# A relational GNN kernel: the aggregation over four relations as seven half-size block products per relation

**Trace summary.** How to read it: one execution, slowest core, us unless ns; L and a number is a source line. 1 busy time by engine, 2 the same in 40 slices (tenths; PEclk the granted TensorE clock), 3 DMA queues, 4 the chain that set the end, 5 groups by cost and what they waited for, 6 DMA issues and landing times.

```text
span 363.3 us, 4038 instructions
## 1 busy us (share of the span) xinstructions
PE 355.8 (98%) x1515; PEld 218.7 (60%) x1515; DVE 199.3 (55%) x349; ACT 82.2 (23%) x175; POOL 80.9 (22%) x64
## 2 busy tenths in 40 slices
PE   8999999998999999999999999999999999999996
PEld 3459898773488888644444465444555665446542
DVE  5899999998785559743303221035863736221210
ACT  3556663323200000000001004302241641131000
POOL 5000000008799796101010010001210270000000
PEclk9999999999999999999999999999999999999999
DMA  7100005079200000590000181076060000000001
GB/s 242 46 3 3 2 2 218 15 188 369 81 0 2 0 0 2 201 347 2 0 2 0 24 156 53 12 123 97 7 109 2 0 0 3 0 0 2 23 35 58
DMA packets 43828, 22.04 MB, mean 61 GB/s; under 512 B 35552, under 2 KB 36064, under 8 KB 43808
## 3 DMA queue, kind: packets, MB, share of 16 engines
q1 hardware_dynamic: 43280, 20.85, 21.0%
q0 software_dynamic: 240, 0.79, 0.8%
q10 hardware_dynamic: 288, 0.13, 0.1%
HBM read 20.72 MB, written 1.05 MB: 60 GB/s over the span
## 4 chain that ended last, share of the span: by engine, by line
PE 88%; DVE 8%; DMA 1%; ACT 1%; issue 0%; ACTq 0%
PE bank L1247 28%; PE bank L1358 15%; PE bank L1304 13%; PE bank L1477 8%; PE bank L1389 8%; PE bank L601 4%; PE bank L574 4%; PE bank L598 3%; PE bank L1235 2%; DVE h L1049 2%; PE bank L590 2%; DVE lo L1067 1%; DMA bias<-in_edge_type 1%; DVE stats L997 1%; DVE h L1029 1%; DVE adj L1021 1%
## 5 line engine op out<-in xcount | busy, mean ns | idle before, releaser
L1358 PE MATMUL bank<-slots,wall 128*128 128x512 f32 x128 | 55.7, 593 | 0.0
L1358 PEld LDWEIGHTS bank<-slots,wall 128*128 128x128 f32 x128 | 24.0, 190 | 28.7 <-issue 28.7
L1247 PE MATMUL bank<-wall,h_t 128*128 128x512 f32 x64 | 29.0, 594 | 0.5 <-ACT h_t L917 0.5
L1247 PE MATMUL bank<-slots,h_t 128*128 128x512 f32 x64 | 28.7, 594 | 0.8 <-ACT h_t L917 0.8
L1477 PE MATMUL bank<-wall,slots 128*128 128x512 f32 x64 | 28.4, 592 | 0.0
L1247 PE MATMUL bank<-h_t,slots 128*128 128x384 f32 (+2 forms) x96 | 28.0, 451 | 0.0
L601 PE MATMUL bank<-slots 128*128 128x112 bf16 x256 | 27.8, 228 | 0.0
L1389 PE MATMUL bank<-slots 128*128 128x512 f32 x64 | 27.8, 592 | 0.0
L598 PE MATMUL bank<-slots 128*128 128x140 bf16 x128 | 26.3, 242 | 0.0
L1247 PE MATMUL bank<-hi,adj 128*128 128x512 f32 x64 | 25.8, 404 | 0.2
L1247 PE MATMUL bank<-lo,adj 128*128 128x512 f32 x64 | 25.0, 391 | 0.0
(11 more groups left out here) (191 smaller groups left out, 566.8 us busy)
## 6 DMA issues: line engine op xcount, KB each, us to landing
slots<-in_L_gnn_W_rel SPq DMA_DIRECT2D x4, 1024.0 KB, 10.9
slots<-in_L_gnn_W_ffn SPq DMA_DIRECT2D x2, 2048.0 KB, 12.7
slots<-in_L_gnn_Wl SPq DMA_DIRECT2D x32, 64.0 KB, 2.4
slots<-in_L_gnn_Wr SPq DMA_DIRECT2D x32, 64.0 KB, 2.3
x<-in_x SPq DMA_DIRECT2D x4, 256.0 KB, 6.2
bias<-in_L_gnn_W SPq DMA_DIRECT2D x2, 512.0 KB, 5.6
slots<-in_L_gnn_W_self SPq DMA_DIRECT2D x1, 1024.0 KB, 5.4
bias<-in_L_gnn_b_rel SPq DMA_DIRECT2D x4, 256.0 KB, 9.4
```

The lines of the kernel that those rows point to most:

```text
L1247: ins = pe.matmul(bank, left, right, start=start and i == 0, stop=stop and i == len(pairs) - 1)
L1358: ins = pe.matmul(main[m][:], wall[:, r, s, tile(m)], msg[r][:, s, :], start=(r == 0 and s == 0), stop=(r == R - 1 and s == NT - 1))
```

**Timings so far.**

- median of 3 runs: 364.99 us (364.98 to 365.41)
- profiled execution: 365.1 us, span 363.3 us
- granted TensorE clock: 1.00 of full speed
- PE busy: 355.8 us, 98% of the span
- DVE busy: 199.3 us, 55%
- POOL busy: 80.9 us, 22%
- chain that ended last: PE 88%, DVE 8%
- aggregation, L1358: 15% of that chain
- messages, L1304: 13% of that chain

**Reference program.**

```python
h = jnp.maximum(_layernorm(x), 0.0)
x = x + _L0_gnn_ref(h, ...)          # three hops of diffusion over the graph
h = jnp.maximum(_layernorm(x), 0.0)
x = x + _L1_gnn_ref(h, ...)          # the layer that the change acts on
h = jnp.maximum(_layernorm(x), 0.0)
x = x + _L2_gnn_ref(h, ...)          # GCN
h = jnp.maximum(_layernorm(x), 0.0)
x = x + _L3_gnn_ref(h, ...)          # two SAGE layers

def _L1_gnn_ref(x, ...):             # 512 nodes, 512 features, 4 relations, 16384 edges
    xs = x[src]
    for r in range(4):
        w_r = jnp.where(edge_type == r, edge_weight, 0.0)
        total_msg = total_msg + (xs @ W_rel[r] + b_rel[r]) * w_r[:, None]
    agg = segment_sum(total_msg, dst)
    deg = segment_sum(edge_weight, dst)
    h = x @ W_self + b_self + agg / jnp.maximum(deg, 1.0)[:, None]
    x1 = _layer_norm(x + h, ln1_g, ln1_b)
    ffn = gelu(x1 @ W_ffn1 + b_ffn1) @ W_ffn2 + b_ffn2     # 512 -> 1024 -> 512
    return _layer_norm(x1 + ffn, ln2_g, ln2_b)
```

**Modification.** The aggregation takes the form that the messages have: each relation's 512x512 product becomes seven products of 256-row blocks, summed over the relations in shared halves of banks. It runs in two passes; pass p makes node tiles p and p + 2. The combined blocks of the weight matrices come from VectorE (`sum_weights`, four operations for each relation, between its operations for the messages), and the combined blocks of the messages from GpSimd (`combine_messages`, four for each relation); the degree sums on GpSimd are cut into operations of one tile (`add_weights`). VectorE puts the seven products together. The feed-forward takes the tiles in the order 2, 0, 3, 1, and its first product works on pairs of tiles, 256 nodes wide, in eight steps of two feature tiles. Its weights lie in `spare`, and those of the second product are loaded when the aggregation is done.

```diff
-FILLS = [(what, t) for what in (H_REL, H_FFN, H_GCN, H_SAGE1, H_SAGE2) for t in range(NT)]
+FFN_TILES = [2, 0, 3, 1]
+FILLS = [(what, t) for what in (H_REL, H_FFN, H_GCN, H_SAGE1, H_SAGE2) for t in (FFN_TILES if what == H_FFN else range(NT))]
 B = 32
 QB = P // B
 
...
+        rel_step = b0[:, 0:HALF]
 
         def quarter(of, rows, columns):
 
             return of[:, pair[rows], side[columns]]
 
         msg = [place(6), place(7), place(0), place(1)]
-        wf1 = slots[:, 2:4, :].rearrange("p a n -> p (a n)").rearrange("p (k n) -> p k n", k=KT)
+        wf1 = spare[:, 0:KT * F1].rearrange("p (k n) -> p k n", k=KT)
...
+
+        agg_s = [[in_spare[:, 9 + i] for i in range(3)],
+                 [halves(row) for row in (by_sums[:, 0, :], by_sums[:, 1, :], slots[:, 2, 3 * N:4 * N])],
+                 [halves(row) for row in (slots[:, 3, 3 * N:4 * N], slots[:, 4, 3 * N:4 * N], cnt_sum[:, 0, :])],
+                 [halves(row) for row in (cnt_sum[:, 1, :], slots[:, 5, 3 * N:4 * N])] + [node_s[2]]]
+        agg_msg = [[halves(slots[:, 2 + r, i * N:(i + 1) * N]) for i in range(3)] for r in range(R)]
+        agg_row, agg_step = b0[:], both_ways[:, 0, 0:HALF]
         hi[1], lo[1] = sb("hi1", [P, NT, D], F32R), sb("lo1", [P, NT, D], F32R)
         bself, g1, be1, g2, be2, bf2 = (bias[:, i, :] for i in range(6))
...
         sage_bank = [psum[6], psum[7], psum[2], psum[3]]
+        agg_bank = [[psum[0], psum[2], psum[1], psum[3]], [psum[6], psum[7], psum[0], psum[1]]]
+        up_bank = [psum[2], psum[3], psum[2], psum[3], psum[6], psum[7], psum[6], psum[7]]
 
...
@@ -855,6 +877,18 @@
                 pool.wait_ge(rel_t_ready, 4 * r + 2)
                 pool.tensor_tensor(t4, b21, t2, ALU.subtract).then_inc(rel_t_ready, 1)
 
+            def combine_messages(r):
+
+                b11, b12, b21, b22 = (quarter(msg[r], i, j) for i in range(2) for j in range(2))
+                t1, t2, t4 = agg_msg[r]
+                pool.wait_ge(msg_out, STEPS * (r + 1))
+                pool.tensor_tensor(t1, b12, b11, ALU.subtract).then_inc(agg_msg_ready, 1)
+                pool.wait_ge(agg_msg_ready, SUMS * r + 1)
+                pool.tensor_tensor(t2, b22, t1, ALU.subtract).then_inc(agg_msg_ready, 1)
+                pool.tensor_tensor(b12, b22, b12, ALU.subtract).then_inc(agg_msg_ready, 1)
+                pool.wait_ge(agg_msg_ready, SUMS * r + 2)
+                pool.tensor_tensor(t4, b21, t2, ALU.subtract).then_inc(agg_msg_ready, 1)
+
             pool.wait_ge(hop_ready, HOPS * NT)
             combine_rel(0)
             pool.wait_ge(rows_loaded, 16 * 6)
@@ -862,26 +896,37 @@
                 pool.wait_ge(t_ready, use_of(H_REL, t) + 1)
                 pool.tensor_tensor(h[:, t, :], h[:, t, :], bself, ALU.add).then_inc(self_biased, 1)
             combine_rel(1)
-            for t in range(NT):
-                pool.wait_ge(h_ready[TO_REL], t + 1)
-                pool.tensor_tensor(x[:, t, :], x[:, t, :], be2, ALU.add).then_inc(ln2_biased, 1)
             pool.tensor_tensor(cnt_sum[:], wall[:, R, 0:2, :], wall[:, R, 2:4, :], ALU.add).then_inc(cnt_add, 1)
             pool.wait_ge(cnt_add, 1)
             pool.tensor_tensor(cnt_sum[:, 0, :], cnt_sum[:, 0, :], cnt_sum[:, 1, :], ALU.add).then_inc(cnt_add, 1)
+
+            def add_weights(r):
+
+                if r >= 2:
+                    pool.wait_ge(wgt_add, NT * (r - 1))
+                for t in range(NT):
+                    with_this = wall[:, 0, t, :] if r == 1 else wgt_sum[:, t, :]
+                    pool.tensor_tensor(wgt_sum[:, t, :], with_this, wall[:, r, t, :], ALU.add).then_inc(wgt_add, 1)
+
+            add_weights(1)
             combine_rel(2)
-            pool.tensor_tensor(wgt_sum[:], wall[:, 0, :, :], wall[:, 1, :, :], ALU.add).then_inc(wgt_add, 1)
+            combine_messages(0)
+            add_weights(2)
             combine_rel(3)
-            for r in range(2, R):
-                pool.wait_ge(wgt_add, r - 1)
-                pool.tensor_tensor(wgt_sum[:], wgt_sum[:], wall[:, r, :, :], ALU.add).then_inc(wgt_add, 1)
-            pool.wait_ge(wgt_add, R - 1)
-            pool.tensor_tensor(wgt_sum[:, 0:2, :], wgt_sum[:, 0:2, :], wgt_sum[:, 2:4, :], ALU.add).then_inc(wgt_add, 1)
-            pool.wait_ge(wgt_add, R)
+            combine_messages(1)
+            add_weights(3)
+            combine_messages(2)
+            pool.wait_ge(wgt_add, NT * (R - 1))
+            for t in range(2):
+                pool.tensor_tensor(wgt_sum[:, t, :], wgt_sum[:, t, :], wgt_sum[:, t + 2, :], ALU.add).then_inc(wgt_add, 1)
+            pool.wait_ge(wgt_add, NT * (R - 1) + 2)
             pool.tensor_tensor(wgt_sum[:, 0, :], wgt_sum[:, 0, :], wgt_sum[:, 1, :], ALU.add).then_inc(wgt_add, 1)
-            pool.wait_ge(msg_out, R * STEPS)
+            combine_messages(3)
+            for t in range(NT):
+                pool.tensor_tensor(x[:, t, :], x[:, t, :], be2, ALU.add).then_inc(ln2_biased, 1)
             for to, of in ((b2, b2_in), (bl1, bl1_in), (bl2, bl2_in)):
                 pool.dma_start(to, row(of)).then_inc(late_rows_loaded, 16)
-            for t in range(NT):
+            for t in FFN_TILES:
                 pool.wait_ge(t_ready, use_of(H_FFN, t) + 1)
                 pool.tensor_tensor(h[:, t, :], h[:, t, :], bf2, ALU.add).then_inc(ffn_biased, 1)
             pool.wait_ge(late_rows_loaded, 16 * 3)
...
+                empty_ffn(t)
             act.wait_ge(deg_ready, 1)
             act.activation(deg_root[:], out_deg[:], ACT.Sqrt).then_inc(deg_root_ready, 1)
-            root(MID, 0)
-            root(MID, 1)
-            empty_h(H_FFN, 0)
-            root(MID, 2)
-            empty_h(H_FFN, 1)
-            empty_h(H_FFN, 2)
-            root(MID, 3)
-            empty_h(H_FFN, 3)
+            for t in FFN_TILES[2:]:
+                root(MID, t)
 
             act.wait_ge(bf1_loaded, 16)
-            for g in range(GT):
-                act.wait_ge(up_ready, g + 1)
-                act.activation(hid[:, g, :], main[g % 4][:], ACT.Gelu, bias=bf1[:, g:g + 1]).then_inc(up_out, 1)
+            for q in range(GT):
...
@@ -1096,6 +1152,28 @@
             keep_self(3)
             dve.tensor_tensor(a21, a11, a21, ALU.subtract).then_inc(node_s_ready, 1)
 
+            def weight_block(r, j, i):
+
+                return wall[:, r, pair[i], side[j]]
+
+            def sum_weights(r, n):
+
+                a11, a12, a21, a22 = (weight_block(r, j, i) for j in range(2) for i in range(2))
+                s1, s2, s4 = agg_s[r]
+                if n == 0:
+                    dve.wait_ge(wgt_add, NT * max(r, 1))
+                else:
+                    dve.wait_ge(agg_s_ready, SUMS * r + n)
+                if n == 0:
+                    ins = dve.tensor_tensor(s1, a21, a22, ALU.add)
+                elif n == 1:
+                    ins = dve.tensor_tensor(s2, s1, a11, ALU.subtract)
+                elif n == 2:
+                    ins = dve.tensor_tensor(a21, a11, a21, ALU.subtract)
+                else:
+                    ins = dve.tensor_tensor(s4, a12, s2, ALU.subtract)
+                ins.then_inc(agg_s_ready, 1)
+
             dve.wait_ge(rel_rows_loaded, 16 * R)
             p16, p6, p74, p53 = (bank[:].rearrange("p (k n) -> p k n", k=2) for bank in main)
             for r in range(R):
@@ -1109,15 +1187,25 @@
                 link(dve.tensor_tensor(rel_step, brel[r][:, side[0]], brel[r][:, side[1]], ALU.subtract))
                 dve.wait_ge(msg_ready, done + 1)
                 dve.tensor_tensor(c12, p16, right, ALU.add).then_inc(msg_out, 1)
+                if r >= 1:
+                    sum_weights(r - 1, 0)
                 dve.wait_ge(msg_ready, done + 2)
                 dve.wait_ge(msg_out, out_of + 1)
                 dve.tensor_tensor(c12, p6, c12, ALU.add).then_inc(msg_out, 1)
+                if r >= 1:
+                    sum_weights(r - 1, 1)
                 dve.wait_ge(msg_ready, done + 3)
                 dve.wait_ge(msg_out, out_of + 2)
                 dve.tensor_tensor(c22, p74, c12, ALU.add).then_inc(msg_out, 1)
+                if r >= 1:
+                    sum_weights(r - 1, 2)
                 dve.wait_ge(msg_ready, done + 4)
                 dve.wait_ge(msg_out, out_of + 3)
                 dve.tensor_tensor(c22, p53, c22, ALU.add).then_inc(msg_out, 1)
+                if r == 3:
+                    dve.wait_ge(cnt_ready, 1)
+                if r >= 1:
+                    sum_weights(r - 1, 3)
                 dve.wait_ge(msg_ready, done + 5)
                 dve.tensor_tensor(c11, p16, left, ALU.add).then_inc(msg_out, 1)
                 dve.wait_ge(msg_ready, done + 6)
@@ -1126,27 +1214,62 @@
                 dve.tensor_tensor(c21, c21, step, ALU.add).then_inc(msg_out, 1)
                 dve.wait_ge(msg_ready, done + 7)
                 dve.tensor_tensor(c12, p53, c12, ALU.add).then_inc(msg_out, 1)
+            dve.wait_ge(msg_ready, PRODUCTS * R)
+            for n in range(SUMS):
```

(254 more changed lines are left out.)

1 line of the change is left out of this document (removed).

**After the run.** Run time went down by 1.7%.

The changed kernel takes 358.7 us (median of 4 runs, 358.68 to 359.0) against 365.12 us before: a ratio of 0.9825, 95% interval 0.9808 to 0.9842, 6.4 us less. The forecast was 361.6 us with a range of 358.2 to 364.6. The profiled execution spans 357.2 us; before it was 363.3 us.

What follows compares the result with a forecast made beforehand. The prediction took TensorE to bound the kernel, by the number and pace of its instructions. It summed 365.0 - 6.6 (aggregation) + 2.8 (stalls at the messages' ends) + 0.4 (aggregation waits) = 361.6 us, range 358.2 to 364.6.

Steps and rivals of the forecast that it cites:

- the price of the products: Aggregation on TensorE: 224 half-width instructions at 0.216 us, 48.4 us against 55.0 us before, 6.6 us less.
- the feed-forward's first product: First feed-forward product on TensorE: 128 instructions of 256 columns take 27.6 us, the same as before.
- the term of 2.8 us: Messages' ends: VectorE lags with four more operations per relation; 2.5 to 3 us of new TensorE stalls over three relations.
- 14.8 us of operations: VectorE per relation in the messages: seven bank operations at 0.8, two others at about 1.4, four sums at 1.6 us.
- The forecast's 1.64 us: VectorE's sums in the messages: an operation with both operands in SBUF takes 1.64 us while GpSimd works, 0.69 alone.
- the forecast's mechanism: Messages: sums slowed beside GpSimd make VectorE lag until TensorE's sixth and seventh products wait, 2.5 to 3 us in all.
- The strongest way to the other side: GpSimd falls behind; TensorE waits for the last relation's combined weights and in the aggregation, 8 us, 366.5 us; slower 0.08.
- The 0.4 us: Aggregation: VectorE's longer pass is hidden behind second-pass products and two feed-forward steps; 0.4 us put down there.

**Why the prediction was right in its direction and in the price of the products, and wrong in its stalls.**

The main cause of the measured 6.4 us: the aggregation needs one eighth fewer products on TensorE, which is the engine that sets the end, and nothing in the stretch from the messages to the second feed-forward product gives any of it back: that stretch took 134.41 us before and 127.83 us after, 6.6 us less. In the trace the aggregation took 55.06 us before (128 instructions of 512 columns) and 48.46 us after (224 of 256 columns). With one of the seven products issued twice and all else as in the changed kernel, the time was 365.8 us, that of the kernel before within half a microsecond.

- The price of the products held. The forecast took the pace of half-width float32 instructions from the messages, 0.216 us, and got 48.4 us and a gain of 6.6 us; 48.46 us was measured. Two instructions of half width take 0.432 us against 0.429 us for one of full width, so halving the width costs next to nothing. The Trainium skill (TensorE: Matmul & The Clock Gate, "Wait — 56ns, not 53.3ns?") states that back-to-back matmuls start one after the other at their columns over 2.4 GHz plus about 2.5 ns. An estimate from that figure, if each of these instructions is taken as two passes over its columns, is 426.7 + 2.5 = 429.2 ns for 512 columns and 213.3 + 2.5 = 215.8 ns for 256, and the trace agrees with 0.429 and 0.216 us; that there are two passes is read from this agreement alone.
- The forecast gave the feed-forward's first product, made in pairs of tiles (256 nodes wide), the 27.6 us that it had before, and it took 27.63 us both times. The pairs save nothing by their count, but they cover VectorE's work on the last tile: with that product run over all 512 nodes at once, and begun only when all four tiles were ready, the kernel took 365.77 us, since TensorE then waited 4.15 us for the normalisation of the last tile and ran 3 us longer at the half clock. So the order of the next stage can cost the whole gain; whether another partial order, as that of three tiles and then one in the kernel before, would have covered it as well was not measured.
- The step that failed is the term of 2.8 us for TensorE's stalls at the ends of the messages, where VectorE, with four more operations for each relation, was to fall behind. It was 0, so 6.4 us were gained and not the 3.4 us of the forecast. With the combining of weight and message blocks left out altogether, the stretch from the messages to the second feed-forward product took 127.83 us, exactly as with it. The term was mis-sized in the load of VectorE: the forecast gave a relation 14.8 us of operations against TensorE's 12.1 us. In the trace, in the third relation, the four sums took 1.48 + 1.16 + 1.15 + 1.15 = 4.9 us (6.4 forecast), the seven operations that read TensorE's banks 4.8 us (5.6), and the two others 0.78 + 0.74 = 1.5 us (2.8): 11.2 us, under TensorE's pace.
- The reason why the sums were overpriced is their place. The forecast's 1.64 us came from VectorE's operations in SBUF that stand in a row beside GpSimd's. Between steps that read a bank the same sums took 0.87 to 1.66 us, mostly about 1.15, with GpSimd busy 49.4 of the 50.5 us under the messages. With the four sums of each relation in a row, they took 1.64 us each again, TensorE waited 6.1 us in three stalls, and the kernel took 367.8 us. So the forecast's mechanism exists, and the changed kernel's order keeps clear of it. The Trainium skill (SBUF — State Buffer, "SBUF: two separate sides") states that a VectorE operation with two inputs in SBUF and a GpSimd operation that reads SBUF lock the port pair they share: the one that starts first has it for its whole length, and the other fully blocks. The trace agrees that both get longer (0.69 to 1.64 us on VectorE, 1.27 to 1.72 us on GpSimd) and that VectorE's bank operations do not (0.69 us throughout). It differs in size: side by side in a row, both engines start an operation every 1.67 us, less than 0.69 + 1.27 = 1.96 us, so the measured lengths are not one after the other in full. How the bank step between two sums shortens the wait was not taken apart further.
- The strongest way to the other side, GpSimd falling behind until TensorE waits for combined blocks, did not come about: the combined weights of the last relation were done 5 us before TensorE took them, and TensorE waited for nobody in the aggregation.
- The 0.4 us put down for TensorE's waits in the aggregation was 0 too: VectorE's longer pass was hidden, as the forecast said. The first transposition starts at 184.48 us, for a tile that was normalised at 177.1 us, and the tile of the longest way was normalised at 203.0 us, before TensorE came to it at 206.52 us.

**What to carry to other kernels.**

On a kernel that TensorE bounds without gaps, count its instructions and take their pace from a stage of the same form; that gives the gain. Whether the other engines give it back is decided by where their added operations stand: put one between each two steps that already wait for TensorE, not four in a row, and price an operation by neighbours that stand as it will stand. When a stage ends with a chain on another engine, cut the next stage so that part of it needs only what is ready.

**What was not expected of the hardware.**

A wait of TensorE can cost more than its length. In the kernel with the four sums of each relation in a row, waits of 2.14 and 1.50 us left the granted clock at 1.00, and one of 2.47 us was followed by a clock of 0.74 and 0.50 of full speed in the stretches from 150 to 154 us, and by 1.8 us of lost pace. In the kernel with the first feed-forward product at full width, waits of 3.46 and 0.69 us, with four transpositions between them, were followed by 0.50 until about 210 us and by 3.0 us of lost pace. In both the clock rose again while TensorE was busy without a break. The Trainium skill (TensorE: Matmul & The Clock Gate, "What's actually happening") states that the array's clock is throttled by default and that activity releases it. The granted clock of these two runs agrees: it fell behind waits and rose while TensorE worked.
